# Expert stages of a two-layer network: all sixteen experts for every token, or each token's four experts sorted into tiles on the chip

### What is the reference?

```python
logits = x @ router_weight.T + router_bias            # T=1024 tokens, E=16 experts
top_val, top_idx = jax.lax.top_k(logits, 4)
top_val = jax.nn.softmax(top_val, axis=-1)
router_scores = zeros.at[arange(T)[:, None], top_idx].set(top_val)
gate_up = jnp.einsum('th,ehd->etd', x, gate_up_proj) + gate_up_proj_bias[:, None, :]
gate = jnp.minimum(gate_up[..., ::2], 7.0)
up = jnp.clip(gate_up[..., 1::2], -7.0, 7.0)
glu = gate * jax.nn.sigmoid(gate * 1.702)
out = jnp.einsum('etd,edh->eth', (up + 1.0) * glu, down_proj) + down_proj_bias[:, None, :]
out = (out * router_scores.T[:, :, None]).sum(axis=0)  # only 4 of 16 scores are not zero
x = x + 0.5 * out
```

### What was edited?

The router's top four experts of each token now give 4096 pairs of token and expert. On the chip they are sorted by expert into 47 tiles of 128 slots, each tile with one expert (4096/128 = 32, and at most 15 more for tiles that aren't full); the sort is made of small DVE operations and of matmuls with 0/1 matrices. Normed x goes to DRAM as rows. For each tile GpSimd gathers 128 rows by indirect DMA; TensorE transposes them, multiplies with the expert's raw weights (all 16 experts lie in SBUF, addressed by a register) in plain fp32, transposes the hidden values and multiplies again; GpSimd scatters the 128 result rows to DRAM by indirect DMA. When all tiles are out, the rows are loaded back in order of token and added to x with their four shares. Biases are products of a 0/1 column with bf16 rows. Weights of the first expert stage are loaded during the ffn before it, and in the second one five experts are loaded again. The router part is cut to its last lines here; between it and what was there before lie some 40 DVE operations and 48 small matmuls. Lines that are removed are cut too: they stand in the kernel above.

```diff
+PAIRS = TOPK * TB
+TILES = T * TOPK // P + E - 1
+SPARE = P * TILES
+ROWS = SPARE + T * TOPK
+RING = 4
...
-        score_rows = nc.dram_tensor("score_rows", (E, T), F32, kind="Internal").ap()
+        xn_rows = [nc.dram_tensor(f"xn_rows{m}", (T, D), F32, kind="Internal").ap() for m in range(2)]
+        y_rows = [nc.dram_tensor(f"y_rows{m}", (ROWS, D), F32, kind="Internal").ap() for m in range(2)]
...
+        w_all = sb("w_all", [P, E * EX])
...
+            dve.wait_ge(*s.after("router_pe", FOUND))
+            link(dve, "dve", dve.tensor_copy(m_found, banks[2][:, 0:2 * TILES]))
+            m_p, m_v = m_found[:, 0:TILES], m_found[:, TILES:2 * TILES]
+            link(dve, "dve", dve.scalar_tensor_tensor(m_row, m_v, float(P), m_p, ALU.mult, ALU.add))
+            link(dve, "dve", dve.tensor_scalar(m_from_i, m_row, -float(P), None, ALU.add))
+            dve.tensor_scalar(m_from, m_from_i, T - 1, None, ALU.bitwise_and).then_inc(s["router_dve"], 1)
+            link(dve, "dve", dve.scalar_tensor_tensor(m_empty, m_v, 0.0, m_const[:, C_SPARE:C_SPARE + TILES], ALU.is_equal, ALU.mult))
+            dve.scalar_tensor_tensor(m_to, m_row, float(SPARE - P), m_empty, ALU.add, ALU.add).then_inc(s["router_dve"], 1)
...
+        def experts_sync(sp, m, waits, ffn, attn):
+            def load(e):
+                sp.dma_start(w_all[:, e * EX:(e + 1) * EX], a["moe_w"][e]).then_inc(experts_in[m], 16)
+            if m == 0:
+                for w in waits:
+                    sp.wait_ge(*w)
+                for e in (8, 9, 10, 11, 14, 15):
+                    load(e)
...
+        def moe_sync(sp, s, m, between):
+            if m:
+                sp.wait_ge(*s.after("normed", 4))
+            sp.dma_start(m_const, a["router_c"]).then_inc(s["const_in"], 16)
+            rows = xn_rows[m].rearrange("(b p) d -> p b d", p=P)
             for n in range(NHALF):
+                sp.wait_ge(*s.after("normed", 4 * (n + 1)))
+                sp.dma_start(rows[:, 4 * n:4 * n + 4, :], xn[:, 4 * n:4 * n + 4, :]).then_inc(s["xn_out"], 16)
+            if between:
+                between()
+            for r in range(RING):
+                sp.wait_ge(*s.after(f"y_out{r}", USES[r]))
+            back = y_rows[m][SPARE:ROWS, :].rearrange("(k b p) d -> b p k d", k=TOPK, b=TB)
+            for pair in range(4):
+                if pair >= 2:
+                    sp.wait_ge(*s.after(f"y_in{pair % 2}", 32))
+                for b in (2 * pair, 2 * pair + 1):
+                    sp.dma_start(m_back[:, b, :, :], back[b]).then_inc(s[f"y_in{pair % 2}"], 16)
...
+        def moe_pe(pe, s, m, nxt):
             head_turn_pe(pe, s, "moe", 1)
             pe.wait_ge(*s.after("xt_lo", 2 * KC))
             router_pe(pe, s)
+            pe.wait_ge(experts_in[m], EXPERTS_IN[m])
+            pe.wait_ge(bias_split, 1)
+            pe.wait_ge(*s.after("router_dve", OWNED))
+            def turn_x(i):
+                pe.wait_ge(*s.after(f"x_in{i % RING}", 16 * (i // RING + 1)))
+                if i >= 2:
+                    pe.wait_ge(*s.after("x_copied", i - 1))
                 for c in range(KC):
+                    ins = pe.transpose(banks[2 + i % 2][:, c * P:(c + 1) * P], m_x[i % RING][:, c * P:(c + 1) * P], ident[:])
+                ins.then_inc(s["x_turned"], 1)
+            def gate_up(i, offset):
+                if i >= 2:
+                    pe.wait_ge(*s.after("up", i - 1))
+                pe.matmul(banks[i % 2][:], bcast(m_select[:, i], 1, P), bias_rows[:, 0:2 * D], start=True, stop=False)
+                pe.wait_ge(*s.after("x_copied", i + 1))
+                for c in range(KC):
+                    ins = pe.matmul(banks[i % 2][:], m_xt[i % 2][:, c, :], w_all[:, bass.ds(offset + c * 2 * D, 2 * D)],
+                                    start=False, stop=c == KC - 1)
+                ins.then_inc(s["gate_up"], 1)
+            def turn_hid(i):
+                pe.wait_ge(*s.after("hidden", i + 1))
+                if i >= 2:
+                    pe.wait_ge(*s.after("hid_copied", i - 1))
+                for c in range(KC):
+                    ins = pe.transpose(banks[4 + i % 2][:, c * P:(c + 1) * P], m_hid[i % 2][:, c * P:(c + 1) * P], ident[:])
+                ins.then_inc(s["hid_turned"], 1)
+            def down(i, offset):
+                if i >= 2:
+                    pe.wait_ge(*s.after("y_copied", i - 1))
+                pe.matmul(banks[6 + i % 2][:, 0:D], bcast(m_select[:, i], 1, P), bias_rows[:, 2 * D:3 * D], start=True, stop=False)
+                pe.wait_ge(*s.after("hid_copied", i + 1))
+                for c in range(KC):
+                    ins = pe.matmul(banks[6 + i % 2][:, 0:D], m_hidt[i % 2][:, c, :], w_all[:, bass.ds(offset + EW + c * D, D)],
+                                    start=False, stop=c == KC - 1)
+                ins.then_inc(s["down"], 1)
+            offsets = {}
+            turn_x(0)
+            turn_x(1)
+            for i in range(TILES + 2):
+                if i < TILES:
+                    offsets[i] = pe.value_load(m_offset[0:1, i:i + 1], min_val=0, max_val=(E - 1) * EX)
+                    gate_up(i, offsets[i])
+                if 1 <= i <= TILES:
+                    turn_hid(i - 1)
+                if i >= 2:
+                    down(i - 2, offsets.pop(i - 2))
+                if i + 2 < TILES:
+                    turn_x(i + 2)
+            end_pe(pe, nxt)
...
+            def copy_x(i):
+                act.wait_ge(*s.after("x_turned", i + 1))
+                if i >= 2:
+                    act.wait_ge(*s.after("gate_up", i - 1))
+                act.activation(m_xt[i % 2].rearrange("p c q -> p (c q)"), banks[2 + i % 2][:, 0:D], ACT.Copy).then_inc(s["x_copied"], 1)
+            copy_x(0)
+            copy_x(1)
+            for i in range(TILES + 2):
+                if i < TILES:
+                    act.wait_ge(*s.after("gate", i + 1))
+                    if i >= 2:
+                        act.wait_ge(*s.after("hidden", i - 1))
+                    act.activation(m_glu[i % 2], m_gate[i % 2], ACT.Gelu_apprx_sigmoid).then_inc(s["glu"], 1)
+                if i >= 2:
+                    j = i - 2
+                    act.wait_ge(*s.after("down", j + 1))
+                    if j >= RING:
+                        act.wait_ge(*s.after(f"y_out{j % RING}", 16 * (j // RING)))
+                    act.activation(m_y[j % RING], banks[6 + j % 2][:, 0:D], ACT.Copy).then_inc(s["y_copied"], 1)
+                if i + 2 < TILES:
+                    copy_x(i + 2)
+            end_act(act, nxt)
...
+            def copy_hid(i):
+                dve.wait_ge(*s.after("hid_turned", i + 1))
+                if i >= 2:
+                    dve.wait_ge(*s.after("down", i - 1))
+                dve.tensor_copy(m_hidt[i % 2].rearrange("p c q -> p (c q)"), banks[4 + i % 2][:, 0:D]).then_inc(s["hid_copied"], 1)
+            for i in range(TILES + 1):
+                if i < TILES:
+                    dve.wait_ge(*s.after("gate_up", i + 1))
+                    if i >= 2:
+                        dve.wait_ge(*s.after("glu", i - 1))
+                    dve.tensor_scalar(m_gate[i % 2], banks[i % 2][:, 0:D], ALPHA_LIMIT, None, ALU.min).then_inc(s["gate"], 1)
+                    if i >= 2:
+                        dve.wait_ge(*s.after("hidden", i - 1))
+                    dve.tensor_scalar(m_up[i % 2], banks[i % 2][:, D:2 * D], ALPHA_LIMIT + 1.0, 1.0 - ALPHA_LIMIT, ALU.min, ALU.max)\
+                       .then_inc(s["up"], 1)
+                if i >= 1:
+                    copy_hid(i - 1)
+                if i < TILES:
+                    dve.wait_ge(*s.after("glu", i + 1))
+                    dve.wait_ge(*s.after("up", i + 1))
+                    if i >= 2:
+                        dve.wait_ge(*s.after("hid_turned", i - 1))
+                    dve.tensor_tensor(m_hid[i % 2], m_up[i % 2], m_glu[i % 2], ALU.mult).then_inc(s["hidden"], 1)
+            end_dve(dve, s, nxt, lambda n: combine(dve, s, n))
+        def combine(dve, s, n):
+            for first in (4 * n, 4 * n + 2):
+                dve.wait_ge(*s.after(f"y_in{first // 2 % 2}", 32 * (first // 4 + 1)))
+                for k in range(TOPK):
+                    for b in (first, first + 1):
+                        if k:
+                            dve.wait_ge(chain_sem["dve"], chained["dve"] - (b == first or k < TOPK - 1))
+                        ins = dve.scalar_tensor_tensor(x[:, b, :], m_back[:, b, k, :], m_share[:, k, b:b + 1], x[:, b, :],
+                                                       ALU.mult, ALU.add)
+                        if k < TOPK - 1:
+                            chained["dve"] += 1
+                            ins.then_inc(chain_sem["dve"], 1)
+                ins.then_inc(s["x_done"], 1)
+        def moe_pool(pool, s, m, nxt):
+            def gather(i):
+                if i >= RING:
+                    pool.wait_ge(*s.after("x_turned", i - RING + 1))
```

(213 more changed lines are left out.)

226 lines of the change are left out of this document (108 added, 118 removed).

### Where does the old version spend its time?

One profiled execution on the slowest core, in us unless ns is written; L12 is line 12 of the kernel. 1 busy time (PEld: TensorE's weight loads), 2 busy tenths in 40 slices (PEclk: granted clock), 3 DMA queues, 4 the chain that ended last, 5 costly groups with the idle time before them and its releaser, 6 DMA issues. The chain is left out here.

```text
span 1314.6 us, 17328 instructions
## 1 busy us (share of the span) xinstructions
PE 1112.0 (85%) x6088; PEld 779.4 (59%) x6088; DVE 879.6 (67%) x1585; ACT 529.9 (40%) x818; POOL 440.2 (33%) x434
## 2 busy tenths in 40 slices
PE   4995327998899979999999955799888899999997
PEld 3784224443357848777777844344433587777775
DVE  5466789677443447777777769966743577777775
ACT  3333125665643333333333321566565333333332
POOL 2024343330000105555554434432001355555452
PEclk9998658999899989999999977898989799999999
DMA  3100000000010012112222200000000221122210
GB/s 137 51 1 1 0 1 1 2 1 1 1 37 13 0 59 71 70 65 76 80 80 80 54 0 0 1 1 18 32 1 0 98 64 67 70 80 80 80 56 32
DMA packets 19867, 51.38 MB, mean 39 GB/s; under 512 B 6320, under 2 KB 10304, under 8 KB 19808
## 3 DMA queue, kind: packets, MB, share of 16 engines
q1 hardware_dynamic: 18784, 50.29, 11.4%
q10 hardware_dynamic: 1024, 0.30, 0.1%
HBM read 49.41 MB, written 1.18 MB: 38 GB/s over the span
## 5 line engine op out<-in xcount | busy, mean ns | idle before, releaser
L815 POOL TENSOR_TENSOR arena<-arena 128x512 f32<-128x512 f32 x128 | 165.3, 1292 | 305.5 <-DVE arena L799 262.1
L756 DVE TENSOR_TENSOR hid_lo<-arena,hid_hi 128x512 fp32r<-128x512 f32 x128 | 148.4, 1159 | 144.1 <-ACT hid_hi L772 143.0
L1200 DVE TENSOR_REDUCE row_max<-all_banks 128x1 f32<-128x512 f32 (+3 forms) x384 | 191.2, 550 | 73.2 <-PE all_banks L1351 46.0
L772 ACT ACTIVATE hid_hi<-arena 128x512 fp32r<-128x512 f32 x128 | 81.2, 634 | 311.0 <-POOL arena L815 308.7
L392 PE MATMUL all_banks<-xt_hi,wr_hi 128*128 128x512 f32 x512 | 201.3, 393 | 2.0 <-DVE xt_lo L327 2.0
L392 PE MATMUL all_banks<-xt_lo,wr_hi 128*128 128x512 f32 x512 | 200.3, 391 | 0.0
L392 PE MATMUL all_banks<-xt_hi,wr_lo 128*128 128x512 f32 x512 | 200.2, 391 | 0.0
L1039 ACT ACTIVATE arena<-all_banks 128x1024 f32<-128x1024 f32 (+1 forms) x192 | 153.6, 813 | 100.3 <-PE all_banks L1366 77.7
L392 PE MATMUL all_banks<-hid_hi,wr_hi 128*128 128x512 f32 x256 | 103.4, 404 | 20.2 <-DVE hid_lo L756 20.2
L392 PEld LDWEIGHTS all_banks<-xt_hi,wr_hi 128*128 128x128 f32 x512 | 96.9, 189 | 25.5 <-issue 3.0
L392 PEld LDWEIGHTS all_banks<-xt_lo,wr_hi 128*128 128x128 f32 x512 | 97.0, 189 | 20.2
(11 more groups left out here) (207 smaller groups left out, 1938.7 us busy)
## 6 DMA issues: line engine op xcount, KB each, us to landing
arena<-in_moe_w SPq DMA_DIRECT2D x32, 770.0 KB, 5.7
arena<-score_rows SPq DMA_DIRECT2D x32, 512.0 KB, 4.2
arena<-in_attn_wqkv SPq DMA_DIRECT2D x2, 768.0 KB, 5.1
x<-in_x SPq DMA_DIRECT2D x1, 1024.0 KB, 6.2
arena<-in_w1t SPq DMA_DIRECT2D x1, 1024.0 KB, 8.7
arena<-in_w3t SPq DMA_DIRECT2D x1, 1024.0 KB, 11.2
arena<-in_w2t SPq DMA_DIRECT2D x1, 1024.0 KB, 14.4
out<-x SPq DMA_DIRECT2D x1, 1024.0 KB, 4.5
```

Source lines behind the costliest of these rows:

```text
L756: dve.tensor_tensor(hid[u % 2][1][:], m_scaled[u % 2], hid[u % 2][0][:].bitcast(F32), ALU.subtract)\
L772: act.activation(hid[u % 2][0][:], m_scaled[u % 2], ACT.Copy).then_inc(s["hid_hi"], 1)
L815: pool.tensor_tensor(m_scaled[u % 2], m_hid[u % 2], score_wide[par][:, n * HALF:(n + 1) * HALF], ALU.mult)\
L1200: dve.reduce_max(row_max[:, b, GH * g + j, c:c + 1], banks[max_bank(job)[0]][:, 0:w], axis=AX_X)\
```

### How long did it take before?

| | before |
|---|---|
| median of 3 runs | 1312.66 us |
| span of the profiled execution | 1314.6 us |
| TensorE (PE) busy | 1112.0 us, 85% |
| VectorE (DVE) busy | 879.6 us, 67% |
| ScalarE (ACT) busy | 529.9 us, 40% |
| GpSimd (POOL) busy | 440.2 us, 33% |
| bytes moved by DMA | 51.38 MB, mean 39 GB/s |

### Faster or slower?

Slower: a run takes 36.5% more time than it did.

| | before | after |
|---|---|---|
| median | 1312.83 us (4 runs, 1311.96 to 1316.84) | 1793.41 us (4 runs, 1791.13 to 1795.25) |
| ratio to before | | 1.3654, 95% interval 1.363 to 1.3678 |
| span of the profiled execution | 1314.6 us | 1788.9 us |
| mean granted clock of TensorE | 0.928 | 0.808 |
| TensorE busy | 1112.0 us, 85% | 1077.3 us, 60% |

The account below looks back on a forecast made before the run. The expert stages were taken as TensorE streams, then bound by a closed loop: 4.6 us work plus 5.0 us exposed wait, 9.6 us a tile, 451 us for 47, plus 75 us, 526 us a stage; 1760 us predicted, range 1560 to 1960 us.

Parts of the forecast that it names:

- Where the kernel is bound: Two expert stages, about 303 us each, are TensorE streams; each was forecast to grow to 526 us.
- The ring: Expert tile loop: x(i+4) is gathered only after scatter(i), which waits for down(i)'s copy; 5.0 us exposed per tile.
- the copy: In each tile, TensorE waits for the copy of down(i)'s result, 0.6 us.
- The two issues on GpSimd: In each tile, two indirect DMA issues on GpSimd, estimated at 2 us for both.
- The landing behind the gather's end: In each tile, the landing of 128 KB built by GpSimd, estimated at 2.4 us.
- TensorE's own work: Per tile 3.6 us at full clock, about 7 us at half clock; 4.6 us taken because waits lower the clock.
- The sum: A tile takes 9.6 us, 47 take 451 us; with about 75 us more, 526 us a stage; kernel 1759 us.
- the rest of a stage: Head, longer router, first gather and combine of an expert stage add about 75 us.
- The way to the other side: Quick indirect DMAs let GpSimd run ahead: tile 4 us, stage 263 us, kernel about 1232 us; chance of faster 0.09.
- The rival explanation: Rival B of the experiments, expert tiles: fp32 products are the cost; halving them puts the kernel under 1400 us; no chance given.

### Why was the prediction right?

The main cause of the measured outcome: in each tile TensorE waits about 5 us for the x that it needs next, because GpSimd issues that gather (the indirect DMA that fetches x of tile i+4) only behind the scatter of tile i's result, and tile i's down product is the very work that TensorE has just finished. TensorE stands 453.4 us in these waits, and at least 110 us more go to the half clock at which it starts again behind them. With GpSimd's gathers moved four tiles earlier in its own order and nothing else touched, the kernel takes 1156.93 us; as the change has it, 1793.41 us; before the change, 1312.83 us.

Point by point:

- **Where the kernel is bound.** The expert stages were said to be TensorE streams, about 303 us each, and the loss to lie there alone. The stages went from 302.7 and 302.0 us to 545.5 and 540.5 us; attention between them took 239.7 and 238.5 us. 242.8 + 238.5 = 481 us is the whole difference of 480.6 us.
- **The ring.** The prediction followed it in the code: the transpose of x(i+4) stands right behind the down product of tile i on TensorE, and GpSimd's gather i+4 right behind scatter i. In the trace TensorE stands 453.4 us before that transpose until the gather has landed, 5.0 us a tile against 5.0 us forecast. The terms were less exact than their sum. From the end of down to the start of the scatter pass 0.69 us (forecast 0.6 for the copy). The two issues on GpSimd take 0.99 and 0.97 us with 0.30 us between (2.3 us, forecast 2). The landing behind the gather's end takes 1.8 us in the median, 2.8 us from its issue less 0.97 (forecast 2.4). In one tile it took 2.45 us, and for the last ten gathers of the first stage the median is 2.6 us.
- **TensorE's own work** was mis-sized: 4.6 us a tile was forecast, a mix of full and half clock, and 10.53 - 5.0 = 5.5 us was measured. The forecast for full clock throughout, 3.6 us, was near: a tile takes 3.34 us there when nothing waits, and 3.94 us when it starts behind a wait. The other 1.6 us are the clock: the waits keep TensorE at half clock for longer than I took, with a mean granted clock of 0.80 from 521 to 900 us, and 1.00 once the waits are gone. With 32 matmuls whose result nobody uses in each wait the clock was 0.98 and the kernel 110 us faster. TensorE's gate and up products took 300.8 us with the waits and 180.0 us without them.
- **The sum.** The tile loop was forecast at 451 us and took 476 us (501 to 977 us); the rest of a stage at 75 us, and it took 540.5 - 478 = 62.5 us in the second one (loop from 1284 to 1762 us). The first four tiles have their x gathered ahead, so 43 tiles and not 47 pay the wait: 43 x 5.0 + 47 x 5.5 = 474 us. TensorE's work was forecast about 42 us too small in each stage, and the waits were counted for four tiles too many (20 us). With the rest of the stages, about 34 us remain of these errors: 1760 us forecast, 1793.41 us measured. That the number is so near is in part luck; the mechanism is not.
- **The way to the other side** was named as a GpSimd that runs ahead, with 4 us a tile and 1232 us. Quick transfers did not bring it, since each still lands 2.8 us after its issue; the order of the gathers does, with 3.34 us a tile and 1156.93 us. The change's idea, fewer experts at plain fp32, is worth 12% once the ring is open.

The rival explanation, that fp32 products at a poor clock are the cost, is ruled out as the main cause: with one of the two matmuls of each product left out the kernel still took 1674.91 us, and the wait for the gather stayed at 5.1 us a tile. With all products kept and only the gathers moved it took 1156.93 us.

The Trainium skill's page "TensorE: Matmul & The Clock Gate", section "HAM oscillation — how this bites in real kernels", tells of a kernel in which a wait for DMA between short runs of matmuls lowers the clock time after time, so that each run begins slow. This trace agrees: in one tile the granted clock was 0.50 for the 1.9 us behind the wait and 1.00 in the last 1.8 us, and over the loop it was 0.80 with the waits and 0.98 with the waits filled. The Trainium skill's page "DMA: Bandwidth & Descriptors", section "Anatomy of one DMA — SWDGE (gpsimd) path", says a DMA from GpSimd costs about 2.0 us plus its bytes at 436 GB/s, which is mostly completion and not setup; for 128 KB that would be 2.3 us, an estimate by that page. The trace has 2.4 us for a scatter and 2.8 us for a gather, from issue to landing, of which 0.99 and 0.97 us are on GpSimd.

### What carries over to other kernels?

When a loop fetches on one engine what another consumes, write down, for each queue, which instruction stands ahead of the fetch, and follow its waits back to the consumer: if they lead to work of the same round, the latency of the fetch is paid in every round, however many buffers there are. Four buffers did nothing here, because the gather stood behind a scatter whose data TensorE made just before it asked for that gather; the buffers' own waits were enough to let it go four tiles earlier. Two engines that are both idle for much of the loop and each wait for the other are the sign of it, and a wait that leaves TensorE's clock low should be priced with the slower matmuls behind it.

### What did the runs show of the hardware?

- One round more of lead took the tile from 10.53 to 4.51 us. Two tiles then share one chain of 4.78 us and one tile's work of 3.94 us, so rounds of 4.83 and 3.89 us take turns, where I had expected the chain's full length in each.
- In one tile of the changed kernel the granted clock was 0.98 over a wait of 5.3 us, 0.50 in the first 1.9 us of work behind it, and 1.00 in the last 1.8 us of that tile. So the low clock is paid in the work behind the wait.
- Taking matmuls away from this loop, which waits, lowered the clock of the rest: with one of the two matmuls of each product left out it went from 0.80 to 0.63, and a third of the expected gain was lost (118 us in place of 183 us). Adding matmuls without use raised it to 0.98 and made the kernel 110 us faster. Each of these two is a single run.
- An indirect transfer of 128 rows of 1 KB holds GpSimd for 0.97 to 0.99 us, the next follows 0.30 us later, and this did not change when a tile went from 10.53 to 3.34 us.
- The last ten gathers of the first stage landed 3.6 us after their issue (median), the 32 before them after 2.8 us; the second stage and the kernels with earlier gathers show the same. By the code, a tile that no pair fills gathers one and the same row into all 128 slots, and such tiles come last; that this is the cause isn't shown.
